# Four staggered Sinkhorn chains and a front phase begun beside the table setup

## The edit

Four chains of 16 pairs, one for every four groups, replace the two batches of two. Chain c may begin at slot 4 + 4c and does at most 9.64 ticks in a slot, so that it takes eleven slots and the four overlap in part; slots 0 to 15 are the front phase, 16 to 31 the final one. The front phase's first group runs before the table of `tab_c` is made, and the second's `xb` before that of `tab_lg`. The branch products (A2 times W_branch, into `tab_t2`) are spread over slots 4 to 13. The adapters' B arrives by 16 loads a group that SyncE issues, in the layout that `xb` needs, instead of indirect loads of rows by GpSimd that TensorE transposes and ScalarE and VectorE copy. `xb` writes to a bank of its own, and both its halves come ahead of the back half of the group before. All loops are unrolled.

```diff
-NCHAIN = 2
-NBATCH = NPAIR // (CP * NCHAIN)
+NCHAIN = NPAIR // CP
 HALF = 50
-PER_BODY = 24
...
+NTICK = 2 * HALF + 6
+RATE = 9.64
+A_PTS, C_PTS = 12, 8
+BRANCH = [0] * 4 + [1] * 4 + [2] * 6 + [0] * 2
+def rounds(slot, k, pts):
+    def due(c, part):
+        return min(NTICK, max(0, int(RATE * (slot - 4 * c - 4 + part / pts))))
+    todo = [(c, due(c, k), due(c, k + 1)) for c in range(NCHAIN)]
+    for r in range(max(n1 - n0 for _, n0, n1 in todo)):
+        yield [(c, n0 + r) for c, n0, n1 in todo if n0 + r < n1]
...
-        brow = sb("brow", [P, 2, 2, D])
-        bt = sb("bt", [P, 2, 2, NCH, P])
+        bt = sb("bt", [P, 2, 2, 8 * R, NCH])
...
         def _(sp):
...
+            def load_a(g):
+                u, body = g % 2, g // 2
+                i = adapters(0, 16, g)
+                if body:
+                    sp.wait_ge(xb_mm[u], 2 * body)
+                for w, tab in enumerate((io["bx"][0:NA2], io["bx"][NA1:NA1 + NA2])):
+                    for q in range(8):
+                        sp.dma_start(bt[:, u, w, q * R:(q + 1) * R, :].rearrange("p r c -> p (r c)"),
+                                     tab[bass.ds(i[8 * w + q], 1)].rearrange("i p c -> (i p) c")
+                                     ).then_inc(b_in[u], 16)
...
+            for g in range(2, NGRP):
+                load_a(g)
...
         def _(pe):
...
-                        mm = pe.matmul(ps[32 * j:32 * j + 32, 2 + u, w * P:(w + 1) * P],
-                                       bt[:, u, w, c, 32 * j:32 * j + 32],
+                        mm = pe.matmul(ps[32 * j:32 * j + 32, u, w * P:(w + 1) * P],
+                                       bt[:, u, w, 32 * j:32 * j + 32, c],
                                        xt[:, u, j, c * P:(c + 1) * P],
...
+            xb(0, 0)
+            xb(0, 1)
+            turn(0)
+            query(0)
+            score(0)
+            c_table()
+            for b in range(NGRP):
+                f = b + 1
+                more = f < NGRP
+                if more:
+                    xb(f, 0)
+                    xb(f, 1)
+                if b == 0:
+                    l_table()
+                if BRANCH[b]:
+                    if b:
+                        pe.wait_ge(ms_ok[f % 2], (b - 1) // 2 + 1)
+                    branch(doubles(b), f % 2)
+                if more:
+                    turn(f)
+                    query(f)
+                attend(b)
+                if more:
+                    score(f)
+                cross(b)
+                if BRANCH[b] == 2:
+                    branch(doubles(b) + 1, f % 2)
+                turn2(b)
+                logit(b)
...
         def _(dve):
...
+            def ticks(slot, k, pts):
+                for turn in rounds(slot, k, pts):
+                    for c, m in turn:
+                        tick_first(c, m)
+                    for c, m in turn:
+                        tick_last(c, m)
...
+            for g in range(NGRP):
+                for k in range(C_PTS):
+                    add(g, k // 4, k % 4)
+                    ticks(NGRP + g, k, C_PTS)
```

More of the change, by code:

```diff
@@ L204, in bc, with doubles @@
             return ap.unsqueeze(axis).broadcast_to(shape)
+        def doubles(s):
+            return sum(BRANCH[:s])
         block = ctx.enter_context(nc.Block())
@@ L297, in _ @@
                 sp.wait_ge(xb_mm[u], 2 * NBODY)
[L298 to L312, removed]
+                sp.wait_ge(tw_out[u], 16 * 4)
+            sp.wait_ge(t2_copy, 16 * 7)
+            sp.wait_ge(tw_mm, 16)
+            for g in range(2):
+                load_t2(g)
+                load_x(g)
+            for g in range(NGRP):
+                store_c(g)
+                if g + 2 < NGRP:
+                    load_t2(g + 2)
+                    load_x(g + 2)
             for k in range(4):
@@ L355, in _ @@
-            pe.wait_ge(in_w, 32)
-            pe.wait_ge(in_a2, 16)
-            pe.wait_ge(bind_c, 1)
-            pe.wait_ge(avt_made, 2)
-            for c in range(NCH):
-                for k in range(4):
-                    mm = pe.matmul(ps[32 * k:32 * k + 24, 0, 0:256], wct[:, c * 24:(c + 1) * 24],
-                                   a2_tab[:, c * D + k * 256:c * D + (k + 1) * 256],
-                                   start=(c == 0), stop=(c == NCH - 1))
-            mm.then_inc(tl_mm, 1)
@@ L366, in _, with c_table @@
-            for i in range(8):
+            def c_table():
+                b2v = b2_tab.rearrange("p (i k r) -> p i k r", i=NA2, k=NCH)
+                n = 0
+                for half in range(2):
+                    pe.wait_ge(in_b2[half], 16)
+                    for h in range(H):
+                        for s in range(2):
+                            if n >= 4:
+                                pe.wait_ge(tc_ev, n - 3)
+                            for k in range(2):
+                                c = 2 * h + k
+                                i0 = 32 * half + 16 * s
+                                mm = pe.matmul(ps[:, 4 + n % 4, 256:512], a1v[:, c * P:(c + 1) * P],
+                                               b2v[:, i0:i0 + 16, c, :],
+                                               start=(k == 0), stop=(k == 1))
+                            mm.then_inc(tc_mm, 1)
+                            n += 1
@@ L371, in _ @@
                                        start=(c == 0), stop=(c == NCH - 1))
-            mm.then_inc(tl_mm, 1)
-            pe.wait_ge(tl_ev, 4)
-            pe.wait_ge(tc_ev, 16)
-            for k in range(4):
-                for s in range(2):
-                    rows = slice(32 * k, 32 * k + 24)
-                    mm = pe.matmul(ps[:, 4 + k, s * 24:(s + 1) * 24],
-                                   c24[rows, s * P:(s + 1) * P], ident[rows, rows],
-                                   start=True, stop=True)
@@ L381, in _ @@
-            mm.then_inc(tl_t, 1)
-            pe.wait_ge(tl_ev2, 4)
-            for g in range(8):
-                for j in range(H):
-                    n = 4 * g + j
-                    if n >= 4:
-                        pe.wait_ge(tw_ev, n - 3)
+                mm.then_inc(tl_mm, 1)
+                for i in range(8):
+                    for c in range(NCH):
+                        for k in range(4):
+                            a = a2_tab[:, c * D + (4 * i + k) * 2 * R:c * D + (4 * i + k + 1) * 2 * R]
+                            mm = pe.matmul(ps[32 * k:32 * k + 32, 3, i * 2 * R:(i + 1) * 2 * R], a, a,
+                                           start=(c == 0), stop=(c == NCH - 1))
@@ new lines, in l_table @@
+                mm.then_inc(tl_mm, 1)
+                pe.wait_ge(tl_ev, 4)
+                pe.wait_ge(s_min[0], 2)
+                for k in range(4):
+                    for s in range(2):
+                        rows = slice(32 * k, 32 * k + 24)
+                        mm = pe.matmul(ps[:, 4 + k, 256 + s * 24:256 + (s + 1) * 24],
+                                       c24[rows, s * P:(s + 1) * P], ident[rows, rows],
+                                       start=True, stop=True)
+                mm.then_inc(tl_t, 1)
@@ L500, in body_a @@
-            def body_a(body, first=False, last=False):
-                slot((1, body), (0, body), first)
-                slot(None if last else (0, body + 1), (1, body))
-            pe.wait_ge(tl_ev, 5)
-            pe.wait_ge(tw_ev, 32)
-            slot((0, 0), None, first=True)
-            body_a(0, first=True)
-            with pe.Fori(1, NBODY - 1) as body:
-                body_a(body)
-            body_a(NBODY - 1, last=True)
-            def turn_u(u, k, body, first=False):
+            xb(0, 0)
@@ L523, in turn_u, with final @@
                     mm.then_inc(ut_mm[j % 2], 1)
-            def final(u, half, body, first=False):
+            def final(g, half):
+                u, body = g % 2, g // 2
                 if half == 0:
@@ L570, in _ @@
                 pe.wait_ge(q_ok[u], NBODY)
+                pe.wait_ge(bt_ok[u], NBODY)
                 pe.wait_ge(s_min[u], 2 * NBODY)
-            for batch in range(NBATCH):
-                b0, first = batch * BPB, batch == 0
-                for k in range(2):
-                    turn_u(0, k, b0, first)
-                body_c(b0, first=first)
-                with pe.Fori(b0 + 1, b0 + BPB - 1) as body:
-                    body_c(body)
-                body_c(b0 + BPB - 1, last=True)
+            for k in range(2):
+                turn_u(0, k)
@@ new lines, in gate_exp, with l_table @@
+            def gate_exp():
+                act.wait_ge(in_h, 64)
+                act.activation(gate[:, 1:2], gate[:, 0:1], ACT.Abs).then_inc(gexp, 1)
+                act.wait_ge(gexp, 1)
+                act.activation(gate[:, 2:3], gate[:, 1:2], ACT.Exp, scale=-1.0).then_inc(gexp, 1)
+            def l_table():
+                act.wait_ge(tm_made, 1)
+                act.wait_ge(tl_mm, 1)
+                for k in range(4):
+                    rows = slice(32 * k, 32 * k + 24)
```

(213 more changed lines are left out.)

1125 lines of the change are left out of this document (463 added, 662 removed).

## What the kernel has to compute

```python
x = x + attn(cond(x, A1, B1, ids1), bv_q, bv_k, bv_v)      # x is 128 x 64 x 1024, f32
x = x + ffn(cond2(x, A2, B2, ids2), W_res, W_pre, W_post, H_*_base, gate, W_branch)

def cond(x, A, B, ids):                       # rank 16, one adapter for each of 128 sequences
    return einsum('bnr,bor->bno', einsum('bni,bri->bnr', x, B[ids]), A[ids])
def attn(x, ...):                             # 4 heads of 256, keys and values are x times sign vectors
    attn = where(causal, sigmoid(4 * einsum('bthd,bshd->bhts', Q, K) * scale), 0)
    return einsum('bhts,bshd->bthd', attn, V)
def sinkhorn_log(logits):                     # 4 x 4 for each of 8192 tokens
    Z = logits / 0.1
    for _ in range(50):
        u = -logsumexp(Z + v[..., None, :], axis=-1)
        v = -logsumexp(Z + u[..., :, None], axis=-2)
    return exp(Z + u[..., :, None] + v[..., None, :])
def ffn(x, ...):
    x_norm = x * rsqrt(mean(x * x) + eps)
    H_res = (1 - g) * I + g * sinkhorn_log(x_norm @ W_res.T + H_res_base)
    H_pre, H_post = softmax(x_norm @ W_pre.T + ...), softmax(x_norm @ W_post.T + ...)
    y = einsum('btnc,btn->btc', x_streams, H_pre) @ W_branch
    return einsum('btij,btjc->btic', H_res, x_streams) + einsum('btc,btn->btnc', y, H_post)
```

## Where the time went without the edit

| | |
|---|---|
| median of 3 runs | 829.53 us (823.75 to 831.77) |
| the profiled execution | 823.77 us, span 821.9 us |
| granted TensorE clock, mean | 0.797 |
| TensorE busy | 557.0 us (68%) |
| VectorE busy | 509.2 us (62%) |
| ScalarE busy | 321.6 us (39%) |
| GpSimd busy | 244.6 us (30%) |
| DMA | 165.83 MB, 202 GB/s over the span |

### Its profile

One profiled execution on the slowest core, in us unless ns is written; L12 is line 12 of the kernel. 1 busy time (PEld: TensorE's weight loads), 2 busy tenths in 40 slices (PEclk: granted clock), 3 DMA queues, 4 the chain that ended last, 5 costly groups with the idle time before them and its releaser, 6 DMA issues. The chain is left out here.

```text
span 821.9 us, 16113 instructions
## 1 busy us (share of the span) xinstructions
PE 557.0 (68%) x5516; PEld 390.4 (47%) x5516; DVE 509.2 (62%) x1250; ACT 321.6 (39%) x1168; POOL 244.6 (30%) x276
## 2 busy tenths in 40 slices
PE   3867777777655755465523777676766759789986
PEld 3646665666543544344422444343333435455554
DVE  6000034445488898898889799989888983323333
ACT  0212235444456556655663344444444421111110
POOL 0203056666641244041003312332121214433430
PEclk9978989999966667667665768976565769989999
DMA  8927459875732442240054046667062678999995
GB/s 240 372 111 261 163 176 365 312 278 207 273 90 86 157 158 59 99 157 0 1 178 156 1 165 226 250 231 272 9 244 88 230 255 284 352 328 330 333 345 227
DMA packets 64180, 165.83 MB, mean 202 GB/s; under 512 B 8885, under 2 KB 30146, under 8 KB 63810
## 3 DMA queue, kind: packets, MB, share of 16 engines
q1 hardware_dynamic: 51330, 134.46, 45.0%
q0 software_dynamic: 8448, 26.55, 10.3%
q10 hardware_dynamic: 4352, 4.20, 1.5%
HBM read 124.62 MB, written 44.76 MB: 206 GB/s over the span
## 5 line engine op out<-in xcount | busy, mean ns | idle before, releaser
L542 PE MATMUL ps<-cbuf 128*64 128x256 f32 x1024 | 162.0, 464 | 79.5 <-DVE xt L1223 33.6
L542 PEld LDWEIGHTS ps<-cbuf 128*64 128x64 f32 x1024 | 82.4, 163 | 143.6 <-issue 80.0
L1223 DVE TENSOR_TENSOR xt<-xt,ps 128x512 f32<-128x512 f32 x128 | 84.0, 680 | 102.1 <-PE ps L550 102.1
L1011 DVE TENSOR_REDUCE small<-st 128x64 f32<-128x256 f32 x388 | 142.9, 409 | 0.0
L1379 POOL TENSOR_TENSOR ubuf<-d_all,u_all 128x512 f32<-128x512 f32 (+1 forms) x64 | 69.2, 1102 | 244.2 <-PE ps L521 224.9
L1004 DVE TENSOR_TENSOR st<-kc,uv 128x256 f32<-128x256 f32 x196 | 85.6, 477 | 17.2 <-ACT uv L682 16.4
L1004 DVE TENSOR_TENSOR st<-kr,uv 128x256 f32<-128x256 f32 x192 | 82.8, 472 | 18.5 <-ACT uv L682 18.3
L677 ACT ACTIVATE lcol<-small 128x64 f32<-128x64 f32 x196 | 50.0, 256 | 101.0 <-DVE small L1011 94.0
L677 ACT ACTIVATE lrow<-small 128x64 f32<-128x64 f32 x200 | 50.8, 256 | 94.5 <-DVE small L1011 85.4
L550 PE MATMUL ps<-av,obd 32*128 32x256 f32 x512 | 85.9, 460 | 0.0
L806 ACT ACTIVATE cbuf<-ps 128x512 f32<-128x512 f32 x64 | 36.0, 587 | 126.0 <-PE ps L521 125.9
(11 more groups left out here) (138 smaller groups left out, 782.8 us busy)
## 6 DMA issues: line engine op xcount, KB each, us to landing
xt<-in_x SPq DMA_DIRECT2D x32, 1024.0 KB, 7.5
xt<-in_xrow SPq DMA_DIRECT2D x32, 1024.0 KB, 7.4
out<-xt SPq DMA_DIRECT2D x32, 1024.0 KB, 5.2
cbuf<-tab_t SPq DMA_DIRECT2D x128, 128.0 KB, 3.2
cbuf<-in_a2c SPq DMA_DIRECT2D x1, 4096.0 KB, 15.3
tab_c<-bt SPq DMA_DIRECT2D x1, 2048.0 KB, 7.2
tab_t<-av ACTq DMA_DIRECT2D x16, 128.0 KB
tab_t<-soft ACTq DMA_DIRECT2D x16, 128.0 KB
```

Of the source, the lines that this page charges most:

```text
L542: pe.matmul(ps[64 * q:64 * q + 64, 4 + j, h * HD:(h + 1) * HD], ut[:, u, j, n * P + 64 * q:n * P + 64 * q + 64], t2[:, u, 2 * j + q, :], s ...
L1011: dve.tensor_reduce(s4(c), t4(c), AX, ALU.add).then_inc(k_sum[c], 1)
L1223: dve.tensor_tensor(v, v, ps[:, 4 + j, :], ALU.add).then_inc(f_ok[j], 1)
```

## Measured

New time over old: 0.954, so faster.

The changed kernel takes 790.29 us (median of 10 runs, 786.32 to 794.75) against 828.94 us (10 runs, 823.75 to 832.0): ratio 0.954, 95% interval 0.950 to 0.957, so 38.7 us less. The profiled execution of before (823.8 us) lies at the low end of its runs and that of after (795.6 us) at the high end, so the two traces differ by 28 us only.

A forecast was written before the change was run, and what follows sets the result against it. VectorE was taken to set the pace in the middle of the kernel. Start 120, chained slots 508, lone-chain latency 36 and last five slots 89 sum to 753 us; with 12 us added, the forecast was 766 us, range 738 to 800.

The forecast's parts named there:

- the mechanism of the chained slots: Middle of the kernel: VectorE sets the pace at 0.91 us a tick; 424 ticks spread over 23 slots, not about 16.
- the last five slots: End of the final phase, slots without chains: 5 × 17.9 = 89 us.
- The step on the start of the front phase: Up to the start of slot 4: slot 0 ends at 80 us, then 3 × 13.4 us, 120 us.
- The charge for SyncE's 16 adapter loads: Part of 12 us added for branch matmuls in throttled slots and SyncE issuing 16 small adapter loads a slot.
- The chained slots: The 23 slots with chains: 424 × 0.9 + 23 × 5.5 = 508 us, plus 36 us where one chain stands alone.
- the latency of a lone chain's ticks: Eight slots with one chain: a tick takes about 1.7 us, adding some 4.5 us a slot, 36 us in all.
- The rival that every chained slot stays at 28 us: In-order queues, branch matmuls and SyncE's issue hold all 23 chained slots: 853 us; slower by over 1% given 0.04.

## Afterwards

### Why the prediction was right in direction and 24 us too low

Forecast were 766 us (738 to 800), measured 790.3 us, 38.7 us less than before where 63 us less were forecast. The direction held, and so did the mechanism of the chained slots; three terms of the sum were mis-sized, and one part of the change was overlooked. The stages below are those of the profiled execution, which took 795.6 us, 5 us over the median.

The gain did not come where the forecast had it. Against the trace of the kernel before the forecast took 48 us from the time up to slot 3 and 10 us from slots 4 to 26, and left the last five slots and the tail as they were. Measured were 21.6 us gained, 6.0 us lost, and 12.5 us gained. That the total still fell into the range is in part luck: 27 us too little at the start and 16 us in the chained slots stand against 14 us too much at the end.

**The main cause of the gain is the stagger of the four Sinkhorn chains, with the branch products in the slots that it loosens.** With the chains put back in pairs, and nothing else changed, the kernel took 821.8 us: 31.5 of the 38.7 us were gone. With the branch products put back in setup as well it took 823.8 us: 33.5 us were gone. The ticks are as many as before. Staggered, the final phase runs its share of about 200 over eleven slots instead of seven or eight, and in the slots with one chain they fill VectorE's idle time. Four of these, 23 to 26, took 17.7 us each against the 13.9 us of the last five without a chain: 3.8 us for 9.64 ticks, 0.39 us a tick. Slots 16 to 22 with two chains of 15 ticks took 33.6 us in the paired kernel, (33.6 − 13.9) / 30.3 = 0.65 us a tick. Slot 16 also carries the change from one phase to the other, so 0.65 is a little high; without that slot it is 0.59.

**The stagger also makes room for the branch products.** With the 16 double products put back in setup alone the kernel took 810.6 us, 20.3 us more; with chains paired and products in setup it took 823.8 us. So moving the products is worth 20.3 us with staggered chains and 2.0 us with paired ones. A slot that waits for one chain's steps has time on TensorE: there a double product costs 1.2 us, in a front slot without a chain 4.5 us. The forecast counted 160 matmuls of these products, the traces have 128; no term rested on that count.

**The step on the start of the front phase failed most.** Forecast were 80 us for the end of slot 0 and 13.4 us for each of slots 1 to 3, together 120 us; measured were 92.0 and 54.8 us, together 146.8, 27 us more. The rate of 13.4 us was taken from a stretch of before in which loads are issued as soon as their buffer is free. In the changed kernel the loads of groups 2 and 3 stood in SyncE's in-order queue behind stores that wait for the tables. With these loads moved ahead of the stores slots 1 to 3 took 36 us, slot 0 ended 7 us later, slot 3 ended at 135.2 us, and the kernel took 779.8 us, 10.5 us less. Some of the 27 us is spread: two other kernels with the same program up to slot 3 ended it at 143.7 and 140.5 us. The 12 us that slot 0 ended late no run took apart.

**The charge for SyncE's 16 adapter loads was unneeded.** With two loads of the same bytes in their place the kernel took 791.1 us.

**The chained slots took 572 us where 556 were forecast.** The slots with one chain took 20.4 us in the front phase (forecast 18.7) and 17.7 in the final one. That this term came out near is luck in part. It added 4.5 us a slot for the latency of a lone chain's ticks, but by its own prices 9.64 ticks of 1.7 us are 16.4 us, against 9.64 × 0.9 + 5.5 = 14.2 us of VectorE's work, which is 2.2 us more and not 4.5. Front slots 8 to 11, with two chains, took 27.0 us against 22.9; with the branch products in setup these took 24.9 us. The forecast gave the products, SyncE's loads and all else together 12 us, and priced a weighing as before. The time in which a weighing, the multiplication of a tick, runs grew to 192.6 us, from 85.6 + 82.8 = 168.4 us on the page of before; the last section tells of it.

**The last five slots were forecast at 17.9 us each and took 13.9**, so the forecast was 20 us too high there, of which 6 us went to the tail behind the last addition, which it left out. Part of it is a reading: the 17.9 us came from a window's count of matmuls, while by the additions these five slots took 16.5 us each in the kernel before (82.7 us). The rest, 2.7 us a slot, is a part of the change that was overlooked in the diff: GpSimd now fetches the rows of `tab_av` for group g + 1 after the spreads of group g, one group earlier than before. With the old order put back alone the kernel took 804.6 us and these slots 17.9 us each. In the kernel before the fetch for groups 9 to 15 began 5.0 to 7.1 us ahead of the matmuls and took 5.0 to 6.9 us to land, and each time the matmuls began within 0.25 us of the landing. That unrolling had done it was a theory that fell: the kernel before with all its loops unrolled took 828.1 us.

**The rival that every chained slot stays at 28 us, 853 us in all, did not come true.** The 23 slots took 24.9 us on average. Slots 8, 9, 14 and 18 came near 28 us, and only slots with three chains went well beyond it (12, 13, 16 and 17, with 33.5, 35.0, 39.3 and 32.1 us).

Taken one at a time out of the changed kernel the stagger, the branch products in the slots and the early fetch cost 31.5, 20.3 and 14.3 us, more than the whole gain. The first two overlap, as their joint price of 33.5 us shows; the fetch was not undone together with another part. What the rest of the change costs or gives (adapter blocks in their final layout, the new order of TensorE) was not run alone.

### What to carry to other kernels

Work that runs beside other stages is cheapest where it is spread so thin that it only fills the idle time of its engine; two such chains in step fill one stretch and leave the next idle. A stretch that waits for a chain's latency is the place for the matmuls of setup. Where a setup is overlapped with the first steps, look at each in-order queue that issues loads: a store that waits for a table holds back every load behind it. And for every fetch, set its lead, from issue to the first use, against its landing time. In the kernel before a lead of 5 to 7 us met a landing of 5 to 7 us, and the slots where nothing else hid it took 16.5 us instead of 13.9; no busy engine shows that.

### What the runs showed of the hardware

The weighing, a VectorE instruction with two inputs in SBUF, the on-chip memory, takes longer where GpSimd works at the same time. In the trace of the changed kernel the 318 weighings that no tensor instruction of GpSimd overlaps took 419 ns on average, the 70 that one overlaps 1006 ns; in the kernel before it is 419 ns for 336 and 833 ns for 52. The excess is 70 × 0.587 = 41 us against 52 × 0.414 = 22 us. The difference of some 19 us is all that the weighings' durations grew by, from 184.1 to 203.6 us in sum (two that overlap each other count twice here, and once in the 168.4 and 192.6 us of the pages). Timeline of the changed kernel around 301 us:

```profile
300.95 3.05 DVE L1007 TENSOR_TENSOR zone<-zone 128x256 f32<-128x256 f32 x2
...
301.52 0.77 POOL L1200 TENSOR_TENSOR cbd<-c_g,con 128x256 f32<-128x256 f32 x1
...
302.25 0.45 POOL L1211 TENSOR_TENSOR lbd<-lg_g,con 128x160 f32<-128x160 f32 x1
302.67 1.04 POOL L1189 TENSOR_TENSOR mbd<-m_g,con 128x512 f32<-128x512 f32 x1
...
303.92 0.73 DVE L1014 TENSOR_REDUCE zone<-zone 128x64 f32<-128x256 f32 x2
```

Two weighings that take 0.84 us by themselves took 3.05 us, until 0.3 us after GpSimd's three instructions in a row had ended. The Trainium skill, "SBUF — State Buffer", section "SBUF: two separate sides", says that the two engines share a port pair as an exclusive lock, held for a whole instruction, which a VectorE instruction with two SBUF inputs needs against a GpSimd instruction that reads SBUF. This trace agrees with that, and the reduction, with one input, is not slowed: the 50 that a tensor instruction of GpSimd overlaps took 412 ns on average, the other 338 took 411 ns. No run here took GpSimd's work away to show it apart.
